# Attention work moved between the steps of a recurrence: rope projection, normalising, values and scalar copies

## The edit

Rope projection of a narrow tile moves from phase 1 to phase -2, so that of unit g + 1 stands in the step of unit g's latent scores (not for the first unit of a tile). Rotation's first half moves from 1 to 0, normalising to 7 (from 4 in wide and 6 in narrow tiles), turning and copying probabilities in narrow tiles from 8 to 9, outputs from 15 to 14. Values of a narrow tile are split: the first chunk of 128 keys at phase 11, the others at 12. ScalarE issues exponentials and probability copies behind its writes of the state and not ahead of them. Latent projections of a narrow tile are spread over other steps; the warming matmuls and the table of VectorE's empty instructions (SPARE_SLOTS) are changed with it. The one-by-one rows of SPARE_SLOTS are left out below.

```diff
@@ -54,23 +54,23 @@
 AFTER_WIDE = 3
 LATENT = {P: dict(q=(1, 2, 3), kv=(4, 5), keep_q=3, keep_kv=5, squares=(4, 6), keys=7, sums=(7, 7), mean=8, diagonal=9,
                   spread=11, scale=11, parts=12, rows=13),
-          HALF_P: dict(q=(1, 1, 2), kv=(2, 3), keep_q=2, keep_kv=3, squares=(3, 4), keys=5, sums=(7, 7), mean=7,
+          HALF_P: dict(q=(1, 1, 3), kv=(4, 4), keep_q=3, keep_kv=4, squares=(4, 5), keys=6, sums=(7, 7), mean=7,
                        diagonal=8, spread=10, scale=10, parts=11, rows=12)}
 PACE = {P: 4, HALF_P: 6}
 PHASES = {P: dict(project_rope=1, project_first=1, copy_q=1, rotate_first=1, scores_latent=3, scores_rope=3, row_max=3,
-                  exponent=4, normalise=4, turn_probs=10, copy_probs=10, values=12, copy_o=12, output_first=14),
-          HALF_P: dict(project_rope=1, project_first=1, project_last=1, copy_q=1, rotate_first=1, rotate_last=2,
-                       scores_latent=4, scores_rope=5, row_max=5, exponent=6, normalise=6, turn_probs=8, copy_probs=8,
-                       values=12, copy_o=12, output_first=15, output_last=15)}
-SPLIT_PHASES = dict(low_q=2, low_probs=9)
+                  exponent=4, normalise=7, turn_probs=10, copy_probs=10, values=12, copy_o=12, output_first=14),
+          HALF_P: dict(project_rope=-2, project_first=1, project_last=1, copy_q=1, rotate_first=0, rotate_last=2,
+                       scores_latent=4, scores_rope=5, row_max=5, exponent=6, normalise=7, turn_probs=9, copy_probs=9,
+                       values_first=11, values_last=12, copy_o=12, output_first=14, output_last=14)}
+FIRST_OF_TILE = {P: {}, HALF_P: dict(project_rope=1, rotate_first=1)}
+SPLIT_PHASES = dict(low_q=2, low_probs=10)
 OUTPUT_FIRST = {P: C, HALF_P: C}
 SPLIT = len(TILES) - 2
 SPLIT_UNIT = FIRST[SPLIT]
 SPLIT_KEYS = TILES[SPLIT][0]
 SPLIT_STEP = SPLIT_KEYS + HALF_P - 1
-AT_END = {P: {}, HALF_P: {1: dict(values=10, copy_o=10, output_first=14, output_last=14)}}
-SPLIT_AT_END = {2: dict(output_first=14, output_last=14),
-                1: dict(values=14, copy_o=14, output_first=16, output_last=16)}
+AT_END = {P: {}, HALF_P: {1: dict(values_last=11, copy_o=11)}}
+SPLIT_AT_END = {1: dict(values_first=14, values_last=14, copy_o=14, output_first=16, output_last=16)}
 WARM = 4
 WARM_BESIDE_TURN = {1: 4, 2: 4, 3: 3, 4: 2}
 WARM_LATENTS = (8, 6)
...
@@ -111,18 +111,20 @@
             at += FIRST_UNIT[pace]
         before_last = q == len(TILES) - 2
         to_end = FIRST[q + 1] - g
-        phases = {**PHASES[pace], **(SPLIT_PHASES if before_last else {}),
+        phases = {**PHASES[pace], **(FIRST_OF_TILE[pace] if g == FIRST[q] else {}),
+                  **(SPLIT_PHASES if before_last else {}),
                   **(SPLIT_AT_END if before_last else AT_END[pace]).get(to_end, {})}
         for name, phase in phases.items():
             parts.setdefault(at + phase, []).append((name, g))
         if to_end == 1:
             done = max(phases["output_first"], phases.get("output_last", 0))
-            parts.setdefault(at + done, []).append(("add_attention", g))
-            parts.setdefault(at + done + 1, []).append(("sum_blocks", g))
+            parts.setdefault(at + done + 1, []).append(("add_attention", g))
+            parts.setdefault(at + done + 2, []).append(("sum_blocks", g))
         at += PACE[pace] + (AFTER_WIDE if pace == P and to_end == 1 else 0)
     late = {part for step, names in parts.items() if step >= T for part in names}
     assert late == {(name, FIRST[-1] - 1)
-                    for name in ("values", "copy_o", "output_first", "output_last", "add_attention", "sum_blocks")}
+                    for name in ("low_probs", "values_first", "values_last", "copy_o", "output_first", "output_last",
+                                 "add_attention", "sum_blocks")}
     return {step: names for step, names in parts.items() if step < T}, latents
 
 
@@ -749,31 +751,33 @@
                     tr = pe.transpose(out[0:rows, k * P:k * P + P], prob[:, g % 2, k * P:k * P + rows], ident[:])
                 tr.then_inc(tr_mm, 1)
 
-            def values(g):
+            def values(g, which=None):
                 q, _ = UNITS[g]
+                if which != 1:
+                    if q >= SPLIT:
+                        pe.wait_ge(probs_low, g - SPLIT_UNIT + 1)
+                    else:
+                        pe.wait_ge(pt_done, g + 1)
+                    if g == FIRST[q]:
+                        pe.wait_ge(lat_done, 4 * q + 4)
+                    else:
+                        pe.wait_ge(o_done, g)
+                chunks = key_chunks(q)
+                part_of = {None: chunks, 0: chunks[:1], 1: chunks[1:]}[which]
                 if q >= SPLIT:
-                    pe.wait_ge(probs_low, g - SPLIT_UNIT + 1)
-                else:
-                    pe.wait_ge(pt_done, g + 1)
-                if g == FIRST[q]:
-                    pe.wait_ge(lat_done, 4 * q + 4)
-                else:
-                    pe.wait_ge(o_done, g)
-                chunks = key_chunks(q)
-                if q >= SPLIT:
-                    for k, rows in chunks:
+                    for k, rows in part_of:
                         if g == NU - 1 and k == NT // 2:
                             pe.wait_ge(probs_low, g - SPLIT_UNIT + 2)
                         for n, (w, part) in enumerate(PRODUCTS):
                             mm = pe.matmul(o_out(g), split_rows[0:rows, w, k, :],
                                            split_prob[0:rows, g % 2, part, k * P:k * P + P], start=(k == 0 and n == 0),
                                            stop=(k == len(chunks) - 1 and n == 2))
+                else:
+                    for k, rows in part_of:
+                        mm = pe.matmul(o_out(g), kv_rows[0:rows, k, :], prob_t[0:rows, g % 2, k * P:k * P + P],
+                                       start=(k == 0), stop=(k == len(chunks) - 1))
+                if which != 0:
                     mm.then_inc(pv_mm, 1)
-                    return
-                for k, rows in chunks:
-                    mm = pe.matmul(o_out(g), kv_rows[0:rows, k, :], prob_t[0:rows, g % 2, k * P:k * P + P],
-                                   start=(k == 0), stop=(k == len(chunks) - 1))
-                mm.then_inc(pv_mm, 1)
 
             def output(g, which=None):
 
@@ -840,6 +844,10 @@
                         output(g, 1)
                     elif name == "values":
                         values(g)
+                    elif name == "values_first":
+                        values(g, 0)
+                    elif name == "values_last":
+                        values(g, 1)
                     elif name == "turn_probs":
                         turn_probs(g)
                     elif name == "scores_latent":
@@ -854,19 +862,19 @@
                         project_rope(g)
 
 
-            beside_turn = {}
+            beside = {}
             busy = set(range(GI_STEP, GI_STEP + N_GI))
             busy.update(FOLD_STEP + FOLD_PACE * head + k for head in range(NH) for k in range(3))
             for at, parts in parts_at.items():
                 if any(name in ("project_rope", "project_first", "project_last", "scores_latent", "scores_rope",
-                                "values", "output_first", "output_last") for name, _ in parts):
+                                "values_first", "values_last", "output_first", "output_last") for name, _ in parts):
                     busy.add(at)
                 elif any(name == "turn_probs" for name, _ in parts):
-                    beside_turn[at] = WARM_BESIDE_TURN[max(len(key_chunks(UNITS[g][0])) for _, g in parts)]
+                    beside[at] = WARM_BESIDE_TURN[max(len(key_chunks(UNITS[g][0])) for _, g in parts)]
             for end, q in LATENTS.items():
                 phases = LATENT[TILES[q][1]]
                 busy.update(range(end + 1, end + phases["kv"][1] + 1))
-                busy.update(end + r for r in (*phases["sums"], phases["spread"]))
+                beside.update((end + r, 2) for r in (*phases["sums"], phases["spread"]))
 
             pe.wait_ge(cleared, 1)
             pe.wait_ge(filled, 2)
@@ -891,7 +899,7 @@
                 if t not in busy:
                     if t > 0:
                         pe.wait_ge(turned, 4 * t)
-                    stay_warm(rz_bank[0:1, 2 * P:4 * P], w_high[:, 0, 0:2 * P], beside_turn.get(t, WARM))
+                    stay_warm(rz_bank[0:1, 2 * P:4 * P], w_high[:, 0, 0:2 * P], beside.get(t, WARM))
                 step(t)
 
             last = len(TILES) - 1
@@ -1136,15 +1144,16 @@
                 for name, g in sorted(parts_at.get(t, ()), key=lambda part: part[0] == "copy_o"):
                     if name == "copy_o":
                         output_high(g)
-                    elif name == "copy_probs":
+                    elif name == "copy_q":
+                        copy_q(g)
+
+            def after_state(t):
+
+                for name, g in parts_at.get(t, ()):
```

(7 more changed lines are left out.)

## The computation

```python
def cell(h, x):                       # 512 steps, each needs the state of the one before
    i_r, i_z, i_n = jnp.split(x @ W_ih + b_ih, 3, axis=-1)
    h_r, h_z, h_n = jnp.split(h @ W_hh + b_hh, 3, axis=-1)
    r = jax.nn.sigmoid(i_r + h_r)
    z = jax.nn.sigmoid(i_z + h_z)
    n = jnp.tanh(i_n + r * h_n)
    return (1.0 - z) * n + z * h
...
# latent attention over the 512 states, 16 heads
q = (_rmsnorm(x @ w_q_a, q_a_ln) @ w_q_b).reshape(b, s, H, DQ)
ckv = x @ w_kv_a
...
scores = jnp.einsum('bqhd,bkhd->bhqk', qf, kf) * scale     # causal mask follows
p = jax.nn.softmax(scores, axis=-1)
o = jnp.einsum('bhqk,bkhd->bqhd', p, v).reshape(b, s, H * DV)
return o @ w_out
...
x = x + attention(recurrence(cond_2048, x))
x = x + ffn(cond2(x))
```

## Where the time went without the edit

| | |
|---|---|
| median of 3 runs | 1492.88 us (1492.04 to 1495.82) |
| profiled execution's own time | 1496.2 us |
| its span, slowest of 8 cores | 1494.4 us (cores 1484.3 to 1494.4) |
| granted TensorE clock of that core | 0.981 |
| busy: TensorE, VectorE, ScalarE | 1448.3, 1181.2, 891.8 us |
| VectorE's transposes waited for `bank` matmuls | 157.9 us |
| ScalarE's first tanh waited for VectorE's sums | 453.7 us |
| last first tanh of a step | 1377.0 us into the span |

### Profiler output for the unedited kernel

One profiled execution on the slowest core, in us unless ns is written; L12 is line 12 of the kernel. 1 busy time (PEld: TensorE's weight loads), 2 busy tenths in 40 slices (PEclk: granted clock), 3 DMA queues, 4 the chain that ended last, 5 costly groups with the idle time before them and its releaser, 6 DMA issues. The chain is left out here.

```text
span 1494.4 us, 94858 instructions; the slowest of 8 cores (1484.3 to 1494.4 us)
## 1 busy us (share of the span) xinstructions
PE 1448.3 (97%) x38553; PEld 1113.3 (74%) x38553; DVE 1181.2 (79%) x9175; ACT 891.8 (60%) x5752; POOL 33.6 (2%) x63
## 2 busy tenths in 40 slices
PE   5999999999999999999999999999999999999998
PEld 5777777777777777777777777777777777777677
DVE  3777778888688888888888888888888878887743
ACT  4677777766456665566556565665555665665322
POOL 0011111000000000000000000000000000000000
PEclk9999999999699999999999999999999999999989
DMA  6333434431000001010000100000001000001300
GB/s 184 82 85 98 109 90 133 135 94 40 25 25 26 15 25 37 14 36 26 25 25 25 37 25 26 25 25 25 26 25 31 17 5 5 4 5 32 143 2 15
DMA packets 34327, 68.19 MB, mean 46 GB/s; under 512 B 5216, under 2 KB 17760, under 8 KB 33504
## 3 DMA queue, kind: packets, MB, share of 16 engines
q1 hardware_dynamic: 30048, 49.53, 11.1%
q0 software_dynamic: 3840, 12.59, 3.0%
HBM read 55.29 MB, written 6.82 MB: 42 GB/s over the span
## 5 line engine op out<-in xcount | busy, mean ns | idle before, releaser
L1223 DVE STREAM_TRANSPOSE turn<-bank 128x64 f32<-128x64 f32 x2048 | 408.1, 232 | 163.8 <-PE bank L557 157.9
L566 PEld LDWEIGHTS pair<-h_parts,late 128*128 128x128 f16 x8192 | 433.4, 96 | 117.2 <-issue 109.3
L566 PE MATMUL pair<-h_parts,late 128*128 128x2 f16 x8192 | 478.6, 165 | 0.4 <-ACT pair L990 0.4
L962 ACT ACTIVATE n_coef<-pre 128x2 f32<-128x2 f32 x1024 | 206.6, 206 | 454.0 <-DVE pre L1229 453.7
L569 PE MATMUL pair<-h_parts,late 128*128 128x4 f16 x8192 | 472.1, 165 | 0.0
L569 PEld LDWEIGHTS pair<-h_parts,late 128*128 128x128 f16 x8192 | 438.9, 96 | 0.0
L549 PE MATMUL bank<-late,h_parts 128*2 128x256 f16 x8192 | 317.8, 274 | 16.9 <-DVE h_parts L1244 9.3
L557 PE MATMUL bank<-late,h_parts 128*2 128x256 f16 x8192 | 319.2, 275 | 0.0
L1229 DVE TENSOR_REDUCE pre<-turn 128x2 f32<-128x6 f32 x2048 | 266.5, 130 | 1.3
L549 PEld LDWEIGHTS bank<-late,h_parts 128*2 128x2 f16 x8192 | 131.5, 81 | 159.7 <-DVE h_parts L1244 99.1
L1244 DVE TENSOR_TENSOR_SCAN h_parts<-h_coef,pair 128x16 f16<-128x16 f32 x1024 | 191.1, 187 | 44.4
(11 more groups left out here) (225 smaller groups left out, 1517.3 us busy)
## 6 DMA issues: line engine op xcount, KB each, us to landing
raw<-in_ffn POOLq DMA_DIRECT2D x48, 256.0 KB, 3.1
raw<-in_ffn SPq DMA_DIRECT2D x48, 256.0 KB, 3.1
late<-tern_scratch SPq DMA_DIRECT2D x3, 2048.0 KB, 15.2
fold_in<-in_fold SPq DMA_DIRECT2D x16, 320.0 KB, 3.1
fold_in<-in_fold SPq DMA_DIRECT2D x16, 256.0 KB, 2.8
wqk_mem<-in_w_hh SPq DMA_DIRECT2D x4, 768.0 KB, 13.7
tern_scratch<-abs_out SPq DMA_DIRECT2D x24, 128.0 KB, 1.8
tern_scratch<-tern_piece SPq DMA_DIRECT2D x24, 128.0 KB, 2.4
```

What stands on the lines that cost most here:

```text
L566: pe.matmul(terms[:, 1:5:2], w_low[:, c, RZ + m * P:RZ + m * P + P], h_parts[:, c, 6:7].to_broadcast([P, 2]), start=(m % 2 == 0 and c == 0 ...
L962: act.activation(n_coef[:, chunks, 3], pre[:, 0, chunks], ACT.Tanh, scale=0.5 / UP).then_inc((r_and_s, s_rest)[half], 1)
L1223: dve.transpose(turn[:, i, HALF_CHUNKS[half], 1:33], rz_bank[:, i * P + half * HALF_P:i * P + half * HALF_P + HALF_P]).then_inc(turned, 1)
```

## On the chip

The edit cost 1.7% of the run time.

The kernel took 1521.75 us (median of 5 runs) against 1495.82 us before (5 runs): a ratio of 1.017, 95% interval 1.0138 to 1.0202, so it is slower by 1.4 to 2.0%, some 26 us. The profiled execution's slowest core has a span of 1528.3 us and a granted clock of 0.965 (before 1494.4 us and 0.981).

What follows compares the result with a forecast made beforehand. The prediction took the 512 recurrence steps, waiting on TensorE's state matmuls, as the bound. With 2 to 8 us from 40 narrow units and about 3 us from 16 wide ones, it took 7 us off 1492.9: 1486 us, range 1477 to 1495.

Steps and rivals of the forecast that it cites:

- The step that failed: Rope-score step: one key chunk moved there, about 0.35 us, overruns by about 0.35 us, only shifting the loss at 320 keys.
- The step with the projections gives back 0.35 us at 320 keys: Full projection step: nine rope matmuls leaving give about 0.16 us, VectorE's ended wait about 0.19 us.
- Rope projection beside the latent scores overruns by 0.25 us at 320 keys and not at 192: Latent-score step: moved rope matmuls, about 0.3 us, beside scores of 0.79 us overrun by about 0.25 us at 320 keys.
- The first chunk moves the values' loss to the rope scores and costs 0.05 to 0.2 us where it fitted: Rope-score step: moving one chunk only shifts the loss at 320 keys; at 192 or 256 it costs 0.05 to 0.2 us.
- Probability copies behind the state free up to 0.1 us: Narrow units: issuing probability copies behind the state's writes may free another 0.1 us.
- Wide units give 3 us: The 16 wide units: they lose the same VectorE wait as the narrow ones, about 3 us in all.
- The strongest way to the other side: Rope projections and first chunk each overrun by 0.3 to 0.4 us, VectorE's wait returns: 1498 us; slower had chance 0.14.
- The sum of these terms for a narrow unit: Each of 40 narrow units: 0.35 less 0.25 and 0.05, plus up to 0.1, is 0.05 to 0.2 us.

## Afterwards

### Why the prediction was wrong

It forecast 1486 us, range 1477 to 1495 us, and gave a slower kernel a chance of 0.14. The kernel took 1521.75 us, against 1495.82 us before.

**The step that failed** is the price of moving the first chunk's values one step earlier. The forecast counted that as matmul work alone, about 0.35 us beside the rope scores, most of it given back in the values' own step, and put the wait for what these matmuls read at nothing, in the tile of 448 keys as in every other. There the step with the rope scores went from 2.75 us to between 4.77 and 6.40 us, seven times.

**The main cause** of the slower kernel is a wait at the head of seven steps in the tile of 448 keys, which took 127.7 us before and 150.2 us after on the median core (22.5 us of its 26.8 us of loss). The probabilities of this tile are split into high and low halves, and the change puts VectorE's low parts at phase 10 and the first chunk's values at phase 11. The two engines don't reach a step's background work at the same point. VectorE does that of step t behind the gates of step t, when the new state is already there; TensorE does that of step t + 1 ahead of the state's matmuls. A VectorE part at phase 10 is therefore finished about 1.1 us after the moment at which the state's matmuls of step 11 could begin (1267.20 against 1266.10 us). TensorE waited 1.7 us for the low parts in each of the seven steps. The first chunk's values thus keep the recurrence waiting, and the rope scores, which used to run while TensorE waited for the state anyway, come behind that wait. In the first of these steps the state's matmuls began 3.0 us behind the state, where it was 0.28 us before. With the first chunk put back to phase 12 in this tile alone, the changed kernel took 1495.18 us, ratio 1.0004 (0.9988 to 1.0020) to the kernel before, and the tile 126.0 us in place of 150.2. The kernel before, with only its low parts one step later and its values one step earlier in that tile, took 1527.54 us (one execution), with 154.8 us in the tile. The changed kernel with three matmuls at phase 11 that read the high halves alone, and so don't wait for VectorE, took 1496.76 us, with 126.2 us in the tile (one execution; it leaves the low halves of the probabilities out).

**The clock** is the second part of it. TensorE had nothing to execute for 1.7 us in each of these steps. The granted clock of the first of them is 0.73 and its rope scores took 1.73 us where they take 1.00 us at full clock; the second stayed at 1.00, and a later step of 3.7 us, with TensorE busy throughout, stands at 0.50, the lower of the two levels, 1.2 GHz. With sixteen warming matmuls over the wait (1511.72 us, one execution) the clock stayed at 1.00 and 10 of the tile's 24 us went away (150.2 to 140.25 us), while 14.2 us stayed, the wait itself and what it pushes behind it (by estimate 1 us of them the warming matmuls' own). The Trainium skill says in "TensorE: Matmul & The Clock Gate", Part 1, that the throttled state is the default and that activity releases it. The trace agrees in part: the rope scores behind the idle stretch took 1.73 us in the first of the seven steps and 1.00 us behind the warming matmuls, but in the second of the seven the clock stayed at 1.00 over the same 1.7 us without work.

**Where the forecast looked, point by point.**

- *The step with the projections gives back 0.35 us at 320 keys.* Right: 2.86 to 2.52 us, and 0.17 us at 192 keys up to 0.42 us at 384. VectorE's wait for ScalarE's copy, 0.33 us, is gone. From 256 keys on the step behind it takes 0.06 to 0.08 us more (2.52 to 2.59 us at 320), which the forecast did not have.
- *Rope projection beside the latent scores overruns by 0.25 us at 320 keys and not at 192.* Right in kind, too large at 320 keys: 2.51 to 2.64 us, 0.13 (2.51 to 2.75 us at 384 keys, none at 192). The forecast added two durations, 0.79 and 0.3 us; in the trace after they last 0.78 and 0.43 us, but only 0.97 us pass from the start of the first to the state's matmuls (961.04 to 962.01), because the end of one matmul group lies over the start of the next.
- *The first chunk moves the values' loss to the rope scores and costs 0.05 to 0.2 us where it fitted.* Right outside the tile of 448 keys: 2.54 to 2.84 us against 2.83 to 2.61 us at 320 keys, so 0.08 us net; 0.23 us at 256 (2.51 to 2.74 us, with nothing back) and 0.02 us net at 192. In the tile of 448 keys it is the step that failed.
- *Probability copies behind the state free up to 0.1 us.* Missed: the copies moved from the second step of a unit to the third, and neither distance fell (2.52 to 2.59 us and 2.71 to 2.71 us at 320 keys). What sets the third was not found.
- *Wide units give 3 us.* Missed: the first distance fell from 2.89 to 2.70 us on the profiled cores, but the fourth rose from 2.51 to 2.63 us. The 64 steps of the sixteen units took 167.8 to 169.4 us before (median core 169.0) and 169.2 us on every core after, so they give nothing.
- *The strongest way to the other side was overrun and a returned wait on VectorE, with 1498 us.* The size is far off, and the place was not named. It took the split tile as one more narrow tile, although the diff gives it a phase table of its own.
- *The sum of these terms for a narrow unit, 0.05 to 0.2 us.* Its own terms give 0.05 to 0.15 us, so 2 to 6 us for 40 units and not 8.

The unit sums of the other tiles change by -0.12 to +0.06 us. From the first wide unit to step 460 the median core took 841.1 us before, 839.5 us after and 838.6 to 840.0 us in three variants that are alike up to there, so 1.1 to 2.5 us less, and the tile of 448 keys has 1.6 us less once its wait is gone. In the time of whole executions none of it shows: with the wait gone the ratio is 1.0004, and its interval allows at most 0.12%, 1.8 us, of gain. So even without the wait the forecast of 7 us would have been too large.

### What to carry to other kernels

In a software pipeline that numbers its work by step, a part's number is not its time. For each pair of producer and consumer, ask on which side of the critical work each engine does the part of step t: a product made behind it on one engine is too late for the head of the next step on another, even though the numbers differ by one. When a change moves a consumer earlier and its producer later, check every branch of the schedule (here the one tile that splits its probabilities), and count a wait at the head of an in-order queue with all that stands behind it, and with the clock if the engine idles.

### What the runs showed of the hardware

- TensorE was at full clock through the whole tile of 448 keys before, with 126.68 of 127.60 us busy. After 1.70 us without a matmul, 448-column fp32 matmuls ran at little over half speed (1.73 us for two, against 1.00 us). Not every dip came at once: of the steps over 3.3 us from step 460 on, on the profiled core, seven waited for no low parts (3.6 to 4.1 us), one of them at 0.50 from its start to its end; and of those that waited, some stayed at full clock (4.77 us) although their idle time was the same 1.7 us.
- The eight cores ran one program and differed by 11 us in that tile when TensorE idled in it (145.4 to 156.6 us), and by less than 0.1 us when it didn't (126.0 us with the chunk put back, 140.25 us with the warming matmuls). The spread came with the clock, not with the wait.
